# The start order of x slab, key weights and constants, and three moved steps of the first attention groups, in an 8-core attention and expert kernel

### Which function is being tuned?

```python
# x: (4, 4096, 1024); 16 heads of 64; relative positions clipped to +-128
x = x + attn(layernorm(x));  x = x + ffn(layernorm(x))

def attn(x):
    q, k, v = split(x @ Wqkv.T + bqkv)
    content = einsum('bhik,bhjk->bhij', q, k) / sqrt(64)
    rp = einsum('bhik,rk->bhir', q, Wr) + br          # 257 offsets
    pos = take_along_axis(rp, clip(j - i, -128, 128) + 128)
    return softmax(content + pos) @ v

def ffn(x):                                           # 2 shared experts, 16 routed, top 4
    shared = sum_s gelu(x @ up_s.T) @ down_s.T
    gate = top-4 entries of softmax(x @ router.T), else 0
    return shared + sum_r gate_r * (gelu(x @ up_r.T) @ down_r.T)
```

### What does the change do?

The first slab is loaded in four parts with a semaphore each (`d_xs`); the constants move from the SyncE queue behind the slab to the head of the GpSimd queue; the key weights are issued once the four parts have landed, then head selector and edge weights (`d_hs`), query and value weights, and router weights last. VectorE makes the squares of slab 0 (`v_sq0`), ScalarE only the casts. TensorE's first projection waits for each normalized pair (`v_xc`) instead of the whole slab. The third slab is issued behind the store of projection 10. In attention, the logits of group 1 start at step 16 instead of 12, bias rows of blocks 2 and 3 are built ahead of them, the patch of group 0 stands between their rows 5 and 6, the x rows of a head pair are fetched one group later and behind the landed query and extension rows, and the key and value loads of head pair 1 wait for 6 more steps.

```diff
@@ -41,7 +41,7 @@
-    return (3 * j if g == 0 else 12 + 3 * j if g == 1 else (g - 1) * NKC + (14, 17, 21, 24)[j])
+    return (3 * j if g == 0 else 16 + 3 * j if g == 1 else (g - 1) * NKC + (14, 17, 21, 24)[j])
@@ -316,21 +318,14 @@
     def sync_program(E):
-        sync_x(E, 0)
-        for dst, s in ((iden_bf[:, :], iden_i.ap()), (iota_sb[:, :], iota_i.ap()),
-                       (nbr[:, :], nbr_i.ap()),
-                       (hsel[:, :].rearrange("p (f c) -> p f c", f=8), hsel_i.ap()),
-                       (bq_sb[:, :], bq_i.ap()), (bk8_sb[:, :], bk_i.ap()),
-                       (f32c[0:1, 2048:3072], bv_row.ap()),
-                       (bedge[0:64, :], bedge_i.ap()),
-                       (f32c[0:1, 3072:3584], brpad_i.ap())):
-            E.dma_start(out=dst, in_=s).then_inc(d_const, 16)
+        for i in range(4):
+            E.dma_start(out=xslab[0][:, i * 1024:(i + 1) * 1024].rearrange("p (c q) -> p c q", c=2),
+                        in_=bass.AP(xT, i * 256 * S, [[S, 128], [128 * S, 2], [1, 512]])
+                        ).then_inc(d_xs[i], 16)
         sync_x(E, 1)
...
         E.dma_start(out=wraug[67:68, :], in_=rowbf[0:1, 1536:2048]).then_inc(d_br, 16)
-        E.wait_ge(v_xln, 1)
-        sync_x(E, 2)
         for s_i in range(8):
@@ -338,6 +333,10 @@
                             in_=kst[g % 4]).then_inc(d_kst[g % 4], 16)
+                if g == 10:
+                    E.wait_ge(v_xln, 1)
+                    sync_x(E, 2)
             if s_i == 1:
@@ -371,7 +370,10 @@
             sync_e_rows(E, g + 1)
-            if g % 4 == 2 and g < 28:
+            if g % 4 == 3 and g < 28:
+                E.wait_ge(d_q[(g + 1) % 2], 32 * ((g + 1) // 2 + 1))
+                E.wait_ge(d_er[(g + 1) % 2], 32 * ((g + 1) // 2 + 1) + (0 if g % 2 == 0 else 32))
                 sync_x_own(E, g // 4 + 1)
@@ -403,15 +405,27 @@
     def gpsimd_program(E):
+        for dst, s in ((bk8_sb[:, :], bk_i.ap()), (f32c[0:1, 2048:3072], bv_row.ap()),
+                       (f32c[0:1, 3072:3584], brpad_i.ap()), (bq_sb[:, :], bq_i.ap()),
+                       (iden_bf[:, :], iden_i.ap()), (iota_sb[:, :], iota_i.ap()),
+                       (nbr[:, :], nbr_i.ap()), (bedge[0:64, :], bedge_i.ap())):
+            E.dma_start(out=dst, in_=s).then_inc(d_const, 16)
         E.dma_start(out=wraug[0:64, :], in_=wrpadT.ap()).then_inc(d_w, 16)
-        E.dma_start(out=wedge[:, :].rearrange("p (f c) -> p f c", f=8),
-                    in_=wedge_i.ap()).then_inc(d_w, 16)
-        E.dma_start(out=wrt_sb[:, :].rearrange("p (c r) -> p c r", c=8),
-                    in_=bass.AP(wrtT, 0, [[16, 128], [128 * 16, 8], [1, 16]])).then_inc(d_wrt, 16)
+        for i in range(4):
+            E.wait_ge(d_xs[i], 16)
         for dst, src, sem in ((wk, wkT, d_wk), (wq, wqT, d_wq), (wv, wvT, d_wv)):
...
                             in_=src.ap()[c * 128:(c + 1) * 128, :]).then_inc(sem, 16)
+            if dst is wk:
+                E.dma_start(out=hsel[:, :].rearrange("p (f c) -> p f c", f=8),
+                            in_=hsel_i.ap()).then_inc(d_hs, 16)
+                E.dma_start(out=wedge[:, :].rearrange("p (f c) -> p f c", f=8),
+                            in_=wedge_i.ap()).then_inc(d_hs, 16)
+        E.dma_start(out=wrt_sb[:, :].rearrange("p (c r) -> p c r", c=8),
+                    in_=bass.AP(wrtT, 0, [[16, 128], [128 * 16, 8], [1, 16]])).then_inc(d_wrt, 16)
@@ -442,7 +456,7 @@
-            E.wait_ge(t_pv, 2 * NKC if ch == 1 else 4 * (ch - 1) * NKC + 6)
+            E.wait_ge(t_pv, (2 if ch == 1 else 4 * (ch - 1)) * NKC + 6)
             gpsimd_k_load(E, ch)
@@ -478,6 +492,8 @@
         E.wait_ge(v_sqp, g + 1)
+        if j == 0 and s_i == 0:
+            E.wait_ge(d_hs, 32)
         if j == 0 and s_i:
@@ -499,7 +515,10 @@
         mm(E, OA[:, :], mean_bf[:, :], xlnsl[s_i % 3][:, c * 512:(c + 1) * 512], c == 0, c == 7)
-        E.wait_ge(s_sq, n + 1)
+        if s_i == 0:
+            E.wait_ge(v_sq0, c + 1)
+        else:
+            E.wait_ge(s_sq, n - 7)
         mm(E, OB[:, :], mean_bf[:, :], xsq[c % 2], c == 0, c == 7).then_inc(t_sq, 1)
@@ -630,9 +649,10 @@
             x_s = xlnsl[s_i % 3]
-            E.wait_ge(v_xln, s_i + 1)
             if s_i == 0:
                 E.wait_ge(d_wk, 128)
+            else:
+                E.wait_ge(v_xln, s_i + 1)
             n_g = pr_base[s_i + 1] - pr_base[s_i]
@@ -644,6 +664,8 @@
                     for dc in range(8):
+                        if g == 0 and dc % 2 == 0:
+                            E.wait_ge(v_xc, dc // 2 + 1)
                         r = mm(E, PP[g % 2][:, :],
@@ -765,9 +787,9 @@
-    def vector_rp(E, g):
-        for r in range(8):
+    def vector_rp(E, g, rows=range(8)):
+        for r in rows:
             n = g * 8 + r
@@ -836,6 +858,8 @@
                 E.drain()
+                if s_i == 0:
+                    E.drain().then_inc(v_xc, 1)
                 if k == 11:
@@ -1012,7 +1036,7 @@
     def vector_program(E):
-        E.wait_ge(d_const, 9 * 16)
+        E.wait_ge(d_const, 8 * 16)
         E.memset(ones_bf[:, :], 1.0)
@@ -1022,7 +1046,7 @@
         E.drain().then_inc(v_rows0, 1)
-        E.wait_ge(d_w, 32)
+        E.wait_ge(d_w, 16)
         E.tensor_mul(sqr[0][0:64, :], wraug[0:64, :], wraug[0:64, :])
@@ -1039,6 +1063,13 @@
+        for c in range(8):
+            if c % 2 == 0:
+                E.wait_ge(d_xs[c // 2], 16)
+            if c >= 2:
+                E.wait_ge(t_sq, c - 1)
+            x_c = xslab[0][:, c * 512:(c + 1) * 512]
+            E.tensor_mul(xsq[c % 2], x_c, x_c).then_inc(v_sq0, 1)
         for k in range(12):
@@ -1083,12 +1114,14 @@
         vector_edges(E, 0)
+        vector_bias_rows(E, 2)
+        vector_bias_rows(E, 3)
         for g in range(NG - 2):
-            vector_rp(E, g + 1)
+            vector_rp(E, g + 1, range(6))
             if g == 0:
                 vector_patch(E, 0)
-                vector_bias_rows(E, 2)
-                vector_bias_rows(E, 3)
+            vector_rp(E, g + 1, range(6, 8))
             vector_edges(E, g + 1)
@@ -1150,12 +1183,17 @@
         n = s_i * 8 + c
-        if c == 0:
-            E.wait_ge(d_x[s_i % 2], 16 * (s_i // 2 + 1))
+        if s_i == 0:
+            if c % 2 == 0:
+                E.wait_ge(d_xs[c // 2], 16)
+        elif c == 0:
+            E.wait_ge(d_x[s_i % 2], 16 * ((s_i + 1) // 2))
             if s_i >= 3:
...
         E.copy(xlnsl[s_i % 3][:, c * 512:(c + 1) * 512], x_c).then_inc(s_cast, 1)
+        if s_i == 0:
+            return
         if n >= 2:
```

More of the change, by code:

```diff
@@ L217, in sems @@
         return [es.enter_context(nc.semaphore(n)) for n in names.split()]
-    d_const, d_w, d_wk, d_wq, d_wv, d_br, d_xo, d_e = sems(
-        "d_const d_w d_wk d_wq d_wv d_br d_xo d_e")
+    d_const, d_w, d_hs, d_wk, d_wq, d_wv, d_br, d_xo, d_e = sems(
+        "d_const d_w d_hs d_wk d_wq d_wv d_br d_xo d_e")
     d_x = sems("d_x0 d_x1")
+    d_xs = sems("d_xs0 d_xs1 d_xs2 d_xs3")
+    v_sq0, v_xc = sems("v_sq0 v_xc")
     d_vst = sems("d_vst0 d_vst1")
```

### What does the profiler show before the change?

One profiled execution on the slowest core, in us unless ns is written; L12 is line 12 of the kernel. 1 busy time (PEld: TensorE's weight loads), 2 busy tenths in 40 slices (PEclk: granted clock), 3 DMA queues, 4 the chain that ended last, 5 costly groups with the idle time before them and its releaser, 6 DMA issues.

```text
span 2455.4 us, 37856 instructions; the slowest of 8 cores (2434.3 to 2455.4 us)
## 1 busy us (share of the span) xinstructions
PE 2333.8 (95%) x11631; PEld 1092.5 (44%) x11860; DVE 1443.2 (59%) x2411; ACT 1316.8 (54%) x1604; POOL 136.8 (6%) x144
## 2 busy tenths in 40 slices
PE   1999998999999999999999999999999999999999
PEld 0444443444444444444444444444444444444444
DVE  3566574545555555555555676676766545566556
ACT  1443434989999999999999941223221111111110
POOL 3000020100000000000000000000000000000000
PEclk8999998999999999999999999999999999999999
DMA  9332424434343434343433415555545565554563
GB/s 181 117 115 97 125 79 124 117 95 116 91 112 92 106 88 115 94 112 96 113 92 91 95 30 97 84 89 86 82 78 78 122 112 84 93 82 78 87 97 92
DMA packets 188398, 241.25 MB, mean 98 GB/s; under 512 B 9678, under 2 KB 141838, under 8 KB 186160
## 3 DMA queue, kind: packets, MB, share of 16 engines
q0 software_dynamic: 64816, 98.94, 23.9%
q1 hardware_dynamic: 123392, 139.87, 20.7%
HBM read 257.40 MB, written 63.50 MB: 131 GB/s over the span
## 4 chain that ended last, share of the span: by engine, by line
PE 74%; DVE 9%; DVEq 6%; ACT 4%; issue 4%; DMA 3%; SPq 0%; ACTq 0%; POOL 0%; POOLq 0%
PE SP L474 52%; PE OB L474 12%; PE OA L474 11%; DVE edgt L873 2%; ACT bfc L1243 2%; DVEq L801 1%; DVEq L895 1%; DMA f32s<-wupT 1%; DVE edgt L871 1%; DVE big L1003 1%; DMA f32c<-brpad 1%; DVE f32s L776 1%; DMA big<-e_hbm 1%; DVEq L780 0%; DVEq L878 0%
## 5 line engine op out<-in xcount | busy, mean ns | idle before, releaser
L1243 ACT ACTIVATE bfc<-SP 128x1024 bf16<-128x1024 f32 x1024 | 963.6, 1049 | 67.1 <-PE SP L474 56.5
L474 PE MATMUL SP<-big 66*128 66x512 bf16 (+4 forms) x3001 | 780.2, 353 | 22.4 <-DVEq L780 14.9
L474 PE MATMUL SP<-big,f32s 128*128 128x512 bf16 x2821 | 635.1, 380 | 15.8 <-DVE x_own L1012 6.7
L1199 ACT ACTIVATE f32c<-SP 128x512 f32<-128x512 f32 x256 | 152.5, 597 | 673.9 <-PE SP L474 656.6
L474 PEld LDWEIGHTS SP<-big,f32s 128*128 128x128 bf16 x2880 | 280.9, 98 | 355.5 <-issue 20.2
L474 PEld LDWEIGHTS SP<-big 66*128 66x128 bf16 (+1 forms) x3008 | 272.5, 97 | 351.1 <-issue 126.1
L474 PE MATMUL OB<-bfc,f32s 128*128 128x512 bf16 x1024 | 389.3, 380 | 12.7 <-DVE edgt L894 6.6
L474 PE MATMUL OA<-bfc,f32s 128*128 128x512 bf16 x921 | 351.5, 382 | 0.3 <-DVE edgt L892 0.2
L1003 DVE TENSOR_TENSOR big<-f32c,bfc 128x512 bf16<-128x512 f32 x256 | 175.7, 692 | 248.7 <-ACT f32c L1199 245.3
L1012 DVE TENSOR_TENSOR x_own<-x_own,SP 128x512 f32<-128x512 f32 x288 | 193.9, 685 | 70.9 <-PE SP L474 69.0
L776 DVE CAST f32s<-SP 128x257 bf16<-128x257 f32 x256 | 109.8, 429 | 208.6 <-PE SP L474 175.6
(11 more groups left out here) (151 smaller groups left out, 1716.9 us busy)
## 6 DMA issues: line engine op xcount, KB each, us to landing
f32s<-wupT POOLq DMA_DIRECT2D x36, 1024.0 KB, 12.8
rp_hbm<-f32s SPq DMA_DIRECT2D x32, 1024.0 KB, 4.5
big<-rp_hbm SPq DMA_DIRECT2D x32, 768.0 KB, 5.0
big<-wdnT POOLq DMA_DIRECT2D x18, 1024.0 KB, 8.2
f32s<-wdnT POOLq DMA_DIRECT2D x18, 1024.0 KB, 8.2
big<-q_hbm SPq DMA_DIRECT2D x64, 256.0 KB, 6.1
x_own<-xT SPq DMA_DIRECT2D x4, 2048.0 KB, 11.8
big<-xT SPq DMA_DIRECT2D x4, 2048.0 KB, 11.1
```

The lines of the kernel that those rows point to most:

```text
L474: return E.matmul(dst, lhsT, rhs, start=start, stop=stop, skip_group_check=True)
L1199: E.activation(dst, UP[u % 2], AF.Gelu).then_inc(s_u, 1)
L1243: E.activation(pch[c % 4], SP[qk_bank[c][0]][:, :], AF.Exp).then_inc(s_exp, 1)
```

### What were the times without the change?

| | us |
|---|---|
| median of 3 runs | 2465.34 (2461.99 to 2521.64) |
| profiled execution, its own time | 2456.97 |
| span of its slowest core (core 0) | 2455.4 |
| spans of cores 0 to 7 | 2455.4, 2435.9, 2454.3, 2439.6, 2452.9, 2434.3, 2451.5, 2442.1 |
| TensorE busy on core 0 | 2333.8 (95%) |
| VectorE, ScalarE busy | 1443.2 (59%), 1316.8 (54%) |

### What was expected?

It took the start, where TensorE waits for the first normalized slab, and the first attention groups, paced by ScalarE's exponentials, as bounds. Start 18, attention fetches 8 and logits and bias rows 2 made 28: 2465 - 28 = 2437 us, range 2424 to 2454.

### What happened to the run time?

The kernel now needs 0.89% less time.

| | us |
|---|---|
| median before | 2465.34 |
| median after (5 runs) | 2447.31 |
| ratio of comparable runs | 0.9911, 95% interval 0.9883 to 0.9938 (about 22 us; the medians differ by 18) |
| spans after, cores 0 to 7, profiled execution | 2431.1, 2435.3, 2428.8, 2435.5, 2429.9, 2434.3, 2446.8, 2435.5 |

A forecast was written before the change was run, and what follows sets the result against it.

The forecast's parts named there:

- x rows and head loads together: Attention: x rows fetched a group later and head loads six steps later end TensorE's 6.5 us extension-row wait; about 8 us.
- The price of 8 us: Attention: about 8 us back, from some 9 us of ScalarE time lost on the slower core of a pair, 480 to 520.
- the start was sized at 18 us: Start, until TensorE's projections begin: earlier VectorE, moved squares and pairwise first projection save about 18 us on the slowest core.
- VectorE 15 us earlier: Start: with constants first on the other queue VectorE begins at about 10 us instead of 26.01; chain moves by about 15.
- squares 2: Start: squares move from ScalarE, shared by copy and square, to VectorE, which copies a chunk in 0.69; about 2 us less.
- first projection 3: Start: the first projection takes normalized pairs as they are written; about 3 us more saved.
- nearly all on the path: Whole sum: the 28 us saved shorten the kernel almost fully, since TensorE and ScalarE are dense behind it.
- The logits, bias rows and patch: Attention: moving the logits and bias rows touches waits for row copies; counted at about 2 us.
- the 14.9 us of waits for row copies: TensorE's waits for row copies, 14.9 us, most of them early, touched by moving logits and bias rows; about 2 us gained.

### Why was the prediction right, and where its sum was not?

The prediction gave 2437 us and a range of 2424 to 2454; the measured 2447 lies inside. It expected 28 us; the ratio gives about 22, the medians 18. On the cores that were the slower ones of their pairs the profiled executions differ by about 19 us in the mean: 9.7 up to the first exponential, 6.0 in groups 0 and 1, 6.5 in group 2, and 2.7 lost behind them. The prediction had 18, 2, 8 and nothing. It had the right places, and some luck in the total, where a term too small made up for part of one too large.

**The main cause: the start became shorter, and TensorE's wait in group 2, which would have taken the gain back, was shortened too, mostly by starting the key and value loads of head pair 1 six steps later.** With the new start alone the kernel ran at 0.9992 of before. With the whole change but only those loads put back where they were, it ran at 0.9956 instead of 0.9911, about 11 of the 22 us (3 to 19 by the two intervals), and group 2 took 40.8 us in the mean of the cores instead of 32.5. The prediction had named the wait and priced it well (about 8 us; 6.5 in the mean of the slower cores, 39.2 to 32.7), but credited x rows and head loads together. With only the x rows put back the two comparable runs took 2441 and 2443 us, no more than the whole change, and group 2 took 33.9 us. The issue order shows why: x rows are issued behind the extension rows on the same queue, the head loads on another queue within 2 us of the rows. There the two 256 KB loads of query rows took 16.5 us to land on core 0, against 7.1 on the same core with the head loads 7 us later (13.3 against 8.3 in the mean of the cores). The Trainium skill, "DMA: Bandwidth & Descriptors", section "Queues, rings and completion order", says that each DMA engine takes packets from its queues in turn; the two runs agree as far as they go.

The price of 8 us was read from ScalarE's lost busy time, not from TensorE's wait of 6.5 us, and that was the better reading: behind the wait the granted clock of TensorE was 0.50 for 13.6 us, and group 2 on core 0 took 11.2 us more than on core 1. With the head loads put back, one core waited only 1.9 us and still took 37.6 us for group 2, against 30.5 undisturbed.

**The step that failed: the start was sized at 18 us, and its gain was taken to lie on the path by itself.** Its terms, VectorE 15 us earlier, squares 2, first projection 3, add up to 20, not 18. The start measured 9.7 us to the first exponential on the slower cores (11.8 on core 0, from which the terms were read), 4.8 on the others. On core 0 the three terms measured 12.2, 1.6 and 1.5. VectorE did not begin at 10 us, because the last constant landed at 13.8, 8.2 us after its issue; the slab was in flight and the DMA share was 1.01 from 6 to 14 us, which is the likely reason. For the projection, the second one ends 11.5 us earlier and the normalized slab 10.0. The slab's 10.0 is less than 12.2 and 1.6 together.

So a term was missing: 3.6 us of VectorE's 128x512 tensor_scalar, 4.00 us instead of 0.43, which ended 0.28 us after GpSimd's 6.9 us fill. With it the sum of core 0 closes: 12.2 + 1.6 + 1.5 - 3.6 = 11.7 us, and the first exponential came 11.8 us earlier. The weight issues now wait for the slab, and they pushed that fill from 16 us, ahead of VectorE, to 29 us, into the normalization. With the fill moved into GpSimd's wait for the slab the operation took 0.43 us and values of slab 0 ended 4.3 us earlier. The Trainium skill, "SBUF — State Buffer", section "Who interferes with whom", says that a tensor_scalar in a two-port mode and a GpSimd instruction take one port pair by an exclusive lock, while a tensor_tensor does not contend with a GpSimd instruction that only writes. The trace agrees with both: the two tensor_tensors inside the fill kept 0.69 us.

**The parts do not add.** With the start alone the kernel was at 0.9992 of before, and with the attention part alone at 0.9970, against 0.9911 together. With the start alone 7.8 us were saved at slab 0 and none was left at group 3: groups 0 and 1 took 1.9 us more than before, and group 2 rose to 41.8 us in the mean of the cores (35.4 before), where query rows on core 0 took 18.6 us to land. The prediction's words "nearly all on the path, since TensorE and ScalarE are dense behind it" overlooked a later wait that depends on when transfers meet.

Why the new start brings that wait to all eight cores is open. One candidate is the partner core: before, the cores of a pair came to group 2 6.1 to 9.2 us apart and the earlier one passed it in 30.5 to 34.6 us; with the start alone they came 0 to 6.5 us apart and all lost. But with the head loads put back one pair came 8.6 us apart and both its cores lost (37.6 and 37.4 us). The other candidate lies on the core itself, the time from the issue of the query rows to that of the head loads. Before, it was 1.7 to 2.7 us on the four cores that passed quickly and 1.0 to 1.6 on the others; it was 0.3 to 1.9 with the start alone, 0.1 to 1.6 with the head loads put back, and 5.8 to 7.2 with the whole change. With x rows and head loads both put back, the one core at 2.5 us passed in 31.5 us, and the seven at 0.8 to 1.5 took 37.0 to 45.5. The head loads' six steps set this time, and with them back it and the wait came back together; but no run sets it between 1 and 3 us, and why the start alone narrows it none shows.

The logits, bias rows and patch were counted at 2 us; groups 0 and 1 gave 6.0 on the slower cores (2.9 in the mean of all), and two kernels that differ in these three moves only show about 5. The prediction called the 14.9 us of waits for row copies mostly early, but 9.1 of them lie behind 640 us. The 2.7 us lost behind group 2 are mostly those of core 6, which took 8.4 us longer there than before (the other three slower cores changed by -0.2 to 1.6); it shows 16.0 us of waits for row copies against 11.5 on core 0, and why is not shown. Which core is slowest now varies: 6, 5, 6 and 1 in the four comparable runs. So the time, which is that of the slowest of eight, follows whichever core lost most, and can gain less than the 19 us that the slower cores gained in the mean (in the profiled executions 2455.4 to 2446.8).

### What carries over to other kernels?

A gain early in a program counts only if no later wait absorbs it: try the early part alone before adding its saving to the sum. Where two queues are given loads at one point, hold back the ones whose data are not needed next: six steps of delay on loads for two groups ahead were worth about 11 us here, with the rest of the change in place. Price a wait of TensorE by the length of the whole stretch, not by the wait: the clock may fall with it. When instructions of an idle engine move because those ahead of them now wait, look at what they newly stand beside.

### What did the runs show of the hardware?

A 128x512 tensor_scalar on VectorE took 3.1 to 4.5 us beside a 6.9 us fill on GpSimd (eight cores), ending 0.3 us behind it, and 0.43 to 0.52 us without it; copies from PSUM and tensor_tensors kept 0.69 us. Two 256 KB row loads took 7.1 us (median on core 0) with head loads 7 us behind them, 16.5 us with the head loads beside them, and 18.6 us in the kernel with the start alone, where x rows followed 4 us behind them as well. Behind waits of TensorE for such rows of 1.9 us (core 2, head loads put back) and 6.5 us (core 0 before) the granted clock was 0.53 over 11 us and 0.50 over 13.6, and group 2 took 37.6 and 41.7 us instead of 30.5. TensorE's clock also fell while it waited for the normalization, to the lower of its two levels (1.2 of 2.4 GHz), and it ran the first projection there; core 0 after, 34 to 54 us, with the granted clock third from the end:

```profile
34.00:54.00 20.00, 6.18 (x14) 1.60 (x15) 16.00 (x12) 3.39 (x6) 2.12 (x1) 0.50 1.07 169
```
